# Lead-in reordered, both rows' queries side by side in the attention: a decoder layer on 8 cores

### Which function is being tuned?

```python
# state-space block: proj = x @ W_in.T, split in x and gate
x = silu(conv_b + sum_j conv_w[:, j] * shifted(x, j))
ts, Bm, Cm = split(x @ W_x.T)                  # each rms-normalized
dt = softplus(ts @ W_dt.T + b_dt)
state = state * exp(dt * A) + (dt * x) * B     # 1024 channels x 16 states, 64 steps
y = ((state . C) + x * D) * silu(gate)
x = layernorm(x + y @ W_out.T)
# cross-attention, 8 heads of 64; the "tokens" n are the 512 features, the channels the 64 positions
qh, kh, vh = Wq q, Wk k, Wv v
qh = softmax(qh over the 64 of a head) * 64 ** -0.5
kh = softmax(kh over n)
out = Wo (context @ qh) + bo, with context = kh @ vh.T
out = out / max(norm(out), 1e-12) * g * 8
x = layernorm(x + out)
# feed-forward: down(silu(gate(x)) * up(x)), 1792 wide, then residual and layernorm
```

### What does the change do?

In the lead-in, the gate projection is cut into 16 pieces of 256 columns and placed between the matmuls there, in place of two blocks of full width inside the scan loop. The first row's key maxima are taken from scores of one high part each, written to the four banks of the scan, ahead of the first scan; its other key steps and those of the second row come four steps earlier in the loop. GpSimd makes three diagonals and VectorE one, in place of two each. There are four decay buffers in place of three. The weights `wk` and the first row's context are loaded ahead of the gate's weights.

In the attention, `mt` has 64 columns for each row in place of 128 with half of them zero. The queries of both rows are issued back to back, on array rows 0 to 63 and 64 to 127, and the products of both rows alternate, on output partitions 0 to 63 and 64 to 127 of one bank. Between the last scan and the first query stand 14 matmuls of 512 columns whose output is not read.

```diff
 TILES = KC * BC
-DRING, SRING, PRING, QRING = 3, 4, 3, 4
-DRIVES = 3
+DRING, SRING, PRING, QRING = 4, 4, 3, 4
+DRIVES, ERING = 3, 4
 SUM_LAG, GATED_LAG, BACK_LAG, COPY_LAG, OUT_LAG = 2, 3, 6, 7, 8
 DT_GROUPS = [(0, 2), (2, 4), (4, 8)]
-WARM = 5
+WARM, QUERY_WARM = 5, 14
+PIECES = 2 * 2 * KC
 LN_EPS, RMS_EPS = 1e-5, 1e-6
...
-ATT = ["ucat"] + [f"{n}.{j}" for j in range(BC) for n in KEY_USES]
-
-
-READY_STEP, KEY_STEP = {0: 3, 1: 9}, {0: 5, 1: 18}
+ATT = ["ucat"] + [f"{n}.{j}" for j in range(BC) for n in KEY_USES if j > 0 or "key" not in n]
+
+
+READY_STEP, KEY_STEP = {1: 7}, {0: 1, 1: 14}
 KEY_PLAN = {
...
+        dt_ps = [prep_ps, y_ps, ssm_ps]
+        lead_ps = [bank[0], bank[1], bank[2], bank[3]]
 
         ident, ones = sb("ident", [P, P]), sb("ones", [P, P])
...
-        eq_t = sb("eq_t", [P, 2, KC, P])
+        eq_t = sb("eq_t", [P, ERING, KC, P])
...
-        q_ps = [bank[0], bank[1], bank[4]]
+        q_ps = [[bank[0], bank[1]], [bank[3], bank[4]]]
+        turn_ps, ao_ps = [bank[2], bank[5]], bank[6]
 
...
+            load("wk", wk_raw[:, :], wk)
+            load("ctx0", c2[0][:, :], ctx[0])
             for h in range(2):
                 load(f"wing{h}", wing[:, h, :, :], w_gate_half[h])
-            load("wk", wk_raw[:, :], wk)
-            load("ctx0", c2[0][:, :], ctx[0])
             load("ctx_t0", ctx1[0][:, :, 0:64], ctx_t[0])
             load("wv", wv_sb[:, :, :], wv)
...
                 load(f"c{g}", c_all[:, g * GS:(g + 1) * GS, :, :], c_mem[g * GS:(g + 1) * GS].partition_broadcast(P))
+            need(sp, "c0")
...
 
-            for b in range(BC):
-                diagonals(b, 0)
+            for b, g in ((0, 0), (1, 0), (1, 1)):
+                diagonals(b, g)
...
                 silu(p - 1)
+
+            def first_row_high():
+                act.wait_ge(const_done, 1)
+                act.activation(ones_r[:, :], ones[:, :], ACT.Copy).then_inc(ones_r_done, 1)
+                need(act, "wk")
+                act.activation(wk_hi[:, :], wk_raw[:, :], ACT.Copy).then_inc(wk_hi_done, 1)
+                need(act, "ctx0")
+                act.activation(cs[0][:, :], c2[0][:, :], ACT.Copy).then_inc(cs_hi, 1)
+
+            first_row_high()
             silu(PAIRS - 1)
             act.preload_act_table_set(LOG_EXP)
...
 
+            gate_exps(0)
             softplus(0)
             act.wait_ge(neg_done, 1)
             decays(0, 0)
@@ -529,15 +541,14 @@
                 if s // 2 + 2 < UNITS // BC:
                     decays(s // 2 + 2, s % 2)
                 if s == 0:
+                    gate_exps(1)
+                if s == 1:
+                    gate_sigmoids(0)
+                if s == 2:
                     softplus(2)
                 if s == 3:
-                    gate_exps(0)
-                if s == 4:
-                    gate_sigmoids(0)
+                    gate_sigmoids(1)
                 if s == 5:
-                    gate_exps(1)
-                if s == 6:
-                    gate_sigmoids(1)
                     act.wait_ge(const_done, 2)
                     copy_ucat()
                 for d in chunk_at(s, HIGH_STEP):
...
                 act.wait_ge(eq_t_full, t + 1)
-                if t >= 2:
-                    act.wait_ge(ao_full, t - 1)
-                act.activation(eq_t[:, t % 2, :, :], bank[2 + t % 2][:, :].rearrange("p (c t) -> p c t", c=KC),
+                if t >= ERING:
+                    act.wait_ge(ao_full, (t - ERING) // BC + 1)
+                act.activation(eq_t[:, t % ERING, :, :], turn_ps[t % 2][:, :].rearrange("p (c t) -> p c t", c=KC),
                                ACT.Copy).then_inc(eq_t_done, 1)
 
             def attention_out(c):
-                act.wait_ge(ao_full, BC * (c + 1))
+                act.wait_ge(ao_full, c + 1)
                 to = slice(c * P, (c + 1) * P)
-                act.activation(u2[:, to], att_ps[c % 2][:, 0:P], ACT.Identity, bias=bo_sb[:, :]).then_inc(u2_done, 1)
+                act.activation(u2[:, to], ao_ps[:, 0:P], ACT.Identity, bias=bo_sb[:, :]).then_inc(u2_done, 1)
                 act.wait_ge(u2_done, c + 1)
...
 
+            def key_maximum(held, c):
+                return dve.tensor_reduce(km[:, c:c + 1], held[:, :], AX_X, ALU.max)
+
+            def first_row_maximum(c):
+                dve.wait_ge(lead_full, c + 1)
+                key_maximum(lead_ps[c], c).then_inc(km_done, 1)
+
+            dve.wait_ge(wk_hi_done, 1)
+            dve.tensor_tensor(wk_lo[:, :], wk_raw[:, :], wk_hi[:, :].bitcast(F32), ALU.subtract).then_inc(wk_lo_done, 1)
+            dve.wait_ge(cs_hi, 1)
+            dve.tensor_tensor(cs[0][64:P, :], c2[0][64:P, :], cs[0][64:P, :].bitcast(F32),
+                              ALU.subtract).then_inc(cs_lo, 1)
             dve.wait_ge(rms_root, 1)
             dve.tensor_tensor(tst[0:RK, :], ssm_ps[0:RK, 0:P], rms[0:RK, :], ALU.mult).then_inc(tst_done, 1)
 
@@ -642,6 +665,7 @@
 
             dve.tensor_tensor(bcn[RK:64, :, :, :], both(ssm_ps[RK:64, 0:P]), both(rms[RK:64, :]),
                               ALU.mult).then_inc(bcn_done, 1)
+            first_row_maximum(0)
             dve.wait_ge(b_full, 1)
             held_b = ssm_ps[:, 2 * P:2 * P + BC * NS].rearrange("p (b n) -> p b n", b=BC)
             dve.tensor_copy(b_hi[:, :, :].bitcast(F32R), held_b).then_inc(b_hi_done, 1)
...
-                                          ALU.subtract).then_inc(wk_lo_done, 1)
                     dve.wait_ge(cs_hi, j + 1)
                     dve.tensor_tensor(cs[j][64:P, :], c2[j][64:P, :], cs[j][64:P, :].bitcast(F32),
                                       ALU.subtract).then_inc(cs_lo, 1)
                 if name == "key":
                     held, free = att_filled(dve, f"key{c}.{j}")
-                    if j > 0 and c == 0:
+                    if c == 0:
                         dve.wait_ge(nkm_done, j)
-                    dve.tensor_reduce(km[:, c:c + 1], held[:, :], AX_X, ALU.max).then_inc(free, 1)
+                    key_maximum(held, c).then_inc(free, 1)
                     if c == KC - 1:
                         att_read(dve, f"key{c}.{j}")
                         att_read(dve, f"key{c - 1}.{j}")
-                        if j > 0:
-                            dve.wait_ge(kdiag_done, j)
+                        dve.wait_ge(kdiag_done, j)
...
+                            out=mt[j][r:r + 64, 2 * c:2 * c + 2, :], in0=two[r:r + 64, :, r:r + 64],
                             scalar=DH ** -0.5, in1=rz[r:r + 64, 2 * c:2 * c + 2].unsqueeze(2).to_broadcast([64, 2, 64]),
                             op0=ALU.mult, op1=ALU.mult)
                     ins.then_inc(free, 1)
 
             softplus(0)
             dt_times_x(0)
+            gate_bound(0)
+            first_row_maximum(1)
+            du_low(0)
             dt_times_x(1)
-            du_low(0)
-            du_low(1)
+            first_row_maximum(2)
+            first_row_maximum(3)
+            dve.wait_ge(km_done, KC)
+            dve.tensor_scalar(nkm[:, :], km[:, :], -1.0, None, ALU.mult).then_inc(nkm_done, 1)
             scan(0)
             diagonals(0, 1)
+            du_low(1)
             scan(1)
             softplus(1)
-            diagonals(1, 1)
             for s in range(UNITS + GATED_LAG):
                 if 2 <= s < UNITS:
                     scan(s)
                 if s == 2:
+                    gate_bound(1)
+                if s == 3:
                     softplus(2)
-                if s == 3:
-                    gate_bound(0)
                 if s == 4:
                     gate_silu(0)
                 if s == 5:
-                    gate_bound(1)
-                if s == 6:
                     gate_silu(1)
                     dve.wait_ge(const_done, 2)
                 for d in chunk_at(s, LOW_STEP):
...
 
-            def project_gate(h):
-
-                need(pe, f"wing{h}")
-                pe.wait_ge(dt_done, h + 2)
-                for k in range(KC):
-                    mm = pe.matmul(att_ps[h][:, :], xt[:, k, :], wing[:, h, k, :], start=(k == 0), stop=(k == KC - 1))
-                mm.then_inc(gate_full, 1)
+            def gate_pieces(first, last):
+                for piece in range(first, last):
+                    h, half, k = piece // (2 * KC), piece // KC % 2, piece % KC
+                    if (half, k) == (0, 0):
+                        need(pe, f"wing{h}")
+                    cols = slice(256 * half, 256 * half + 256)
+                    mm = pe.matmul(att_ps[h][:, cols], xt[:, k, :], wing[:, h, k, cols], start=(k == 0),
+                                   stop=(k == KC - 1))
+                    if (half, k) == (1, KC - 1):
+                        mm.then_inc(gate_full, 1)
 
             def project_dt(n):
...
-                    pe.wait_ge(conv_step, PAIR_TAPS * PAIRS)
+                    pe.wait_ge(km_done, KC)
                 else:
                     pe.wait_ge(scan_done, u - DRIVES + 1)
                 if u % CHUNK == 0:
```

(102 more changed lines are left out.)

17 lines of the change are left out of this document (5 added, 12 removed).

### What does the profiler show before the change?

The page is one execution under the profiler, slowest core; times in us unless marked ns, Lnnn a source line. Parts: engine busy times, 40 slices in busy tenths (PEclk is TensorE's granted clock), DMA queues, the critical chain, the costliest instruction groups (busy, mean ns, idle before and its releaser), DMA issues.

```text
span 193.7 us, 2749 instructions; the slowest of 8 cores (189.9 to 193.7 us)
## 1 busy us (share of the span) xinstructions
PE 148.0 (76%) x674; PEld 103.0 (53%) x674; DVE 105.5 (54%) x196; ACT 91.1 (47%) x248; POOL 71.0 (37%) x91
## 2 busy tenths in 40 slices
PE   0398348659948489996959799659899879899960
PEld 0397136334536377665737457222467864788840
DVE  0037244790497596677796635139844635345542
ACT  2035538950972757875767501113425664234511
POOL 7102217385426139883819573120522600000000
PEclk9999755557996979999999999965556999999995
DMA  6999529944980000000000000899997000000001
GB/s 173 250 296 340 179 47 332 282 135 107 400 252 0 0 3 0 2 2 0 3 0 0 0 0 3 308 324 284 269 355 221 6 0 0 0 3 2 0 0 54
DMA packets 5067, 22.44 MB, mean 116 GB/s; under 512 B 1563, under 2 KB 1819, under 8 KB 3900
## 3 DMA queue, kind: packets, MB, share of 16 engines
q1 hardware_dynamic: 4044, 11.15, 18.8%
q0 software_dynamic: 864, 11.01, 18.0%
q10 hardware_dynamic: 144, 0.10, 0.2%
HBM read 21.99 MB, written 0.27 MB: 115 GB/s over the span
## 4 chain that ended last, share of the span: by engine, by line
PE 61%; DVE 15%; issue 9%; ACT 7%; DMA 3%; POOL 2%; DVEq 1%; ACTq 0%; SPq 0%; POOLq 0%
PE bank L1172 7%; PE bank L974 5%; DVE state L700 5%; PE bank L900 5%; PE bank L1129 4%; PE bank L1107 4%; PE bank L958 4%; PE bank L1037 4%; PE bank L989 3%; DMA win<-in_w_x_half 3%; PE bank L960 3%; PE bank L1115 3%; PE bank L917 3%; PE bank L1193 2%; ACT decay L470 2%
## 5 line engine op out<-in xcount | busy, mean ns | idle before, releaser
L360 POOL TENSOR_TENSOR prod<-state,c_all 128x512 f32<-128x512 f32 x32 | 41.7, 1323 | 26.2 <-DVE state L700 26.2
L470 ACT ACTIVATE decay<-dt,neg_a 128x126 f32<-128x126 f32 x128 | 40.0, 390 | 5.0 <-DVE state L700 3.6
L700 DVE TENSOR_TENSOR_SCAN state<-decay,bank 128x512 f32<-128x512 f32 x32 | 37.9, 1210 | 2.7 <-PE bank L960 2.2
L958 PE MATMUL bank<-diag_hi,du_t 128*128 128x512 f32 x32 | 18.3, 573 | 14.4 <-DVE state L700 10.5
L958 PEld LDWEIGHTS bank<-diag_hi,du_t 128*128 128x128 f32 x32 | 6.8, 214 | 21.1 <-issue 20.7
L974 PE MATMUL bank<-ident,prod 128*128 128x128 f32 x128 | 17.1, 278 | 0.2 <-POOL prod L360 0.2
L974 PEld LDWEIGHTS bank<-ident,prod 128*128 128x128 f32 x128 | 14.8, 142 | 3.2 <-issue 2.4
L900 PE MATMUL bank<-xt,win 128*128 128x128 f32 x64 | 9.5, 318 | 7.9 <-DMA win<-in_w_x_half 7.9
L1107 PE MATMUL bank<-wq_sb,x 64*128 64x512 f32 x16 | 13.1, 1103 | 2.9 <-DVE x L779 2.8
L398 POOL TENSOR_TENSOR eq<-xq,qr 128x512 f32<-128x512 f32 x8 | 8.3, 1041 | 18.9 <-DVE qr L811 15.5
L960 PE MATMUL bank<-diag_lo,du_t 128*128 128x512 f32 x32 | 14.3, 448 | 0.0
(11 more groups left out here) (161 smaller groups left out, 274.6 us busy)
## 6 DMA issues: line engine op xcount, KB each, us to landing
gw<-in_gate_w POOLq DMA_DIRECT2D x2, 1792.0 KB, 10.3
uw<-in_up_w POOLq DMA_DIRECT2D x2, 1792.0 KB, 11.6
dw<-in_down_w POOLq DMA_DIRECT2D x2, 1792.0 KB, 21.8
win<-in_w_x_half SPq DMA_DIRECT2D x4, 512.0 KB, 8.3
wing<-in_w_gate_half SPq DMA_DIRECT2D x2, 1024.0 KB, 13.9
wout<-in_w_out SPq DMA_DIRECT2D x1, 2048.0 KB, 13.2
c_all<-c_mem SPq DMA_DIRECT2D x2, 512.0 KB, 5.6
gs_bc<-in_gate_s SPq DMA_DIRECT2D x1, 896.0 KB, 16.4
```

The costliest lines, as they stand in the source:

```text
L360: pool.tensor_tensor(prod[:, u // BC % PRING, :, b, :], state[:, u % SRING, :, :], c_all[:, g * GS:(g + 1) * GS, b, :], ALU.mult).then_inc ...
L470: ins = act.activation(decay[:, q % DRING, :, n, 1:L], dt[:, d, :].rearrange("p (b l) -> p b l", b=BC)[:, :, 1:L], ACT.Exp, scale=neg_a[:, ...
L700: dve.tensor_tensor_scan(state[:, u % SRING, :, :].rearrange("p n l -> p (n l)"), decay[:, q % DRING, b, :, :].rearrange("p n l -> p (n l) ...
L958: pe.matmul(to, du_t[:, d % 4, b, :], diag_hi[:, b, states, :].rearrange("p n l -> p (n l)"), start=True, stop=False)
```

### What were the times without the change?

| what | value |
|---|---|
| time, median of 3 runs | 194.2 us (194.06 to 194.21) |
| the profiled execution's own time | 195.29 us |
| its span on the slowest core | 193.7 us |
| TensorE (PE) busy | 148.0 us, 76% |
| VectorE (DVE) busy | 105.5 us, 54% |
| ScalarE (ACT) busy | 91.1 us, 47% |
| GpSimd (POOL) busy | 71.0 us, 37% |
| TensorE busy between 60 and 100 us, in the scan | 34.07 of 40 us, PEclk 0.92 |
| TensorE idle before the first query (from 125.3 us) | 2.84 us |
| VectorE passes of an attention tile (L792, L798, L804, L811) | 675, 684, 676 and 194 ns |
| chain that ended last, by engine | PE 61%, DVE 15%, issue 9%, ACT 7% |

### What was predicted before the run?

The prediction took chains, not one busy engine, to bound the kernel, with TensorE nearly the limit later in the scan and at half clock in the attention. Sum: 194.2 - 8 - 4 = 182.2 us, range 177 to 188.5.

### What happened to the run time?

| kernel | median | runs |
|---|---|---|
| before | 194.2 us | 4 (194.06 to 194.51) |
| after | 181.05 us | 4 (179.59 to 181.78) |

The account below looks back on a forecast made before the run.

Parts of the forecast that it names:

- 8 us from the early scan: Early scan: units 1 to 6 cost 4.0 us each, the rest 2.4; moving gate projection and late key parts saves 8 us.
- 4 from the attention: Attention: pairing halves the query term, column pairing may halve the product, VectorE then sets the pace; 4 us less.
- should also raise the clock: Ahead of the scan: filling holes where TensorE was busy 1.83 of 4 us at clock 0.50 should raise its clock.
- The cost in the lead-in: Gate pieces stand ahead of mean, step-size and first drive matmuls, four key maxima before VectorE's first scan: 1 us lost.
- One microsecond won later: First row's key work leaves a stage where TensorE is busy 34.07 of 40 us: 1 us won.
- the 2.2 that their lengths add up to: Attention: VectorE sets the pace at 2.2 us a tile, three passes of 0.68 and one of 0.19.
- The gain of the product columns: Attention: column pairing may halve the product, which costs TensorE 1.91 us a tile at half clock.
- may keep the clock up a little: Before the first query: 14 warming matmuls fill the 2.84 us hole and may keep the clock up a little.
- may drop it again: Attention: the later wait for the first normalized tile may drop the clock again; no size given.
- The feed-forward stage is unchanged: Feed-forward stage: no change in time, so it adds no term to the sum.
- The way to the other side: Late or half-clock pieces delay scans 10 us, columns don't overlap, warming delays queries 3 us: 195 us; slower given 0.05.

### Why was the prediction right, and where it was not?

The forecast was 182.2 us, as 8 us from the early scan and 4 from the attention. Measured were 181.05 us. Each run below is the changed kernel with something put back. Its difference is taken from the ratios to the kernel before, which was timed again beside each group of runs; "the median core" is the median span of all cores over the runs, 191.4 us before and 177.5 after.

The main cause of the outcome is in two parts. One is that the gate projection and the key work both left the first eleven scan units: with both put back the kernel took 188.82 us, 7.0 us more, and the median core 8.8 more. The other is that in the attention TensorE, until then the full engine at half clock, does two rows' work side by side and hands the pace to VectorE: with the attention put back the kernel took 187.31 us, 6.0 us more, and the median core 6.2 more.

- **The sum came out partly by luck.** On the slowest core the first query came 6.5 us earlier, not 8, and the attention gave 7.1 us, not 4: the two errors cancel in part. On the median core it is 9.4 and 4.0 us.
- **Where the scan would gain.** The prediction read from the chain that units 1 to 6 cost 4.0 us each and the rest 2.4, and looked for the gain early. That is where most of it was: units 0 to 11 went from 36.0 to 26.5 us on the median core and from 35.9 to 27.8 on the slowest.
- **What it is made of.** The prediction gave the 8 us to the gate projection on the chain, together with the first row's high parts, as one sum of costs. With the gate alone back in the loop the kernel took 184.12 us, 2.6 more (median core 3.8); with the key work alone back, 182.21 us, 1.1 more (2.2); with both, 7.0 (8.8). In units 0 to 11 the two nearly add on the median core: 5.6 and 4.5 us alone, 11.2 together. They overlap in the lead-in, where the first scan came 1.2 us earlier with the gate back, 2.9 with the keys back, and 2.7 with both. With both back, ScalarE stood 4.89 us for the gate's matmuls, then did three copies for the keys ahead of the decays, VectorE did 1.78 us of key work ahead of unit 6, TensorE waited for VectorE's scan and came late to the value product, and ScalarE stood another 4.34 us for it. With the gate alone these two waits were 2.04 and 1.22 us. That one delay leads to the next is how the traces read; the runs show the sums.
- **Filling the holes of the lead-in "should also raise the clock".** It did. From 24 to 34 us TensorE's granted clock was 0.50 in the kernel before and 1.00 in the changed one, on all eight cores; with the gate projection alone back in the loop it was 0.50 again on all eight. What this alone is worth was not separated.
- **The cost in the lead-in, forecast at 1 us.** The first scan came 1.0 us later on the slowest core (36.4 against 35.3) and 0.5 on the median core, but as a difference of larger terms. With gate and keys both back in the loop it started at 33.3 us, with the keys alone at 33.8. So the moved work costs 3.0 us there, 2.6 of them with the keys (four maxima on VectorE stand ahead of the first scan), and the rest of the change in the lead-in wins 2.0.
- **One microsecond won later, from the first row's key work leaving a full stage.** It was there, but not on the slowest core. Units 11 to 31 took 46.5 to 46.6 us on every core before, and 45.1 to 45.2 on five cores after; the slowest core and two others took 46.8, with a stretch at half clock in it (on the slowest the clock was 0.57 from 86 to 90 us). With the key work back in the loop it was 46.5 to 46.7 us again on seven of eight cores, with the gate alone back 45.1 to 45.2 on seven of eight.
- **The attention, forecast at 4 us.** This term was mis-sized for the slowest core, where it measured 7.1 us by the traces (31.3 to 24.2 us) and 6.0 by the run, and it was counted without a sum behind it. The mechanism was as said: VectorE became the full engine, busy 3.00 of 3 us from 128 to 137 us, and finished a tile's passes every 1.86 us, not the 2.2 that their lengths add up to. What the prediction left out is how long the clock stays at half. It took the stage to be at half clock throughout, whatever the core. Before, TensorE stood at half clock for 13.7 us of the stage on most cores, which took 28.2 us, and for 20.1 us on the slowest two, which took 31.3; after, all eight took 24.1 to 24.2 us. So 4.0 us are the gain at the usual clock, and the 3.1 more on the slowest core go with its longer half clock. Behind the faster scan the old attention took 30.2 us on the median core, which is where the 6.0 come from.
- **The parts of the attention.** The gain of the product columns was put as "may": 16 products took 1.09 us side by side and 2.02 at full width, and undoing that alone made the stage 3.1 us longer on every core and the kernel 2.3. With each query on all 128 array rows, so that two could not run side by side, the stage took 0.8 us more (25.0) and the kernel 182.34 us, 0.7 more; without the warming 0.8 more on the median core and 182.27 us, by the ratios 0.1 more. The last two are within the uncertainty of the ratios. In the stage that is 4.7 us of single parts against 6.0 for the whole. What the other 1.3 us are, the order of the tiles and four buffers for the turned queries or the parts jointly, was not tried.
- **Warming "may keep the clock up a little", and the later wait "may drop it again".** Both happened. The clock was 1.00 over the first four queries and 0.50 from 128 to 134 us, behind a wait of 2.29 us. Without the warming the first four queries took 3.78 us in place of 1.99, and yet the ratio was 0.932 in place of 0.9313.
- **The feed-forward stage is unchanged.** 34.3 us from the warming matmuls to the end, before and after.
- **The way to the other side** was that weights would come late, that the columns would not overlap and that the warming would delay the queries. TensorE waited once for the gate's weights, 1.25 us; the columns did overlap; the last warming matmul ended and the queries began 3.1 us after the last output projection, with the warming as without it.

That two columns of the array overlap is also what the Trainium skill says in "TensorEngine Tiling (Array Packing)", under Key Properties: different tiles can execute their weight loads and matmuls in parallel. The trace agrees, with 1.09 us against 2.02.

### What carries over to other kernels?

Look at all cores before you divide a gain among stages. The slowest core is the metric, but before and after it is also a core whose clock stood at half for longest. Read on it alone, a gain of 1.4 us late in the scan is invisible, the attention's 4.0 us read as 7.1, and the gate and the keys, each 5.6 and 4.5 us of the early scan, read as 2.9 each. A long stretch on a chain can hold the work of several engines: take its parts away one by one and together, since here 3.8 and 2.2 us alone were 8.8 together. When an engine is near the limit at half clock, halving its terms may hand the pace to the next engine, and the stage then no longer grows when the clock stays low for longer; but what stands behind that engine's last pass still counts, as the products did with 3.1 us. Before moving work ahead of a loop, look at which engine does it just before the first iteration: the matmuls moved to the lead-in cost little, the key work with VectorE's four maxima 2.6 us.

### What did the runs show of the hardware?

- Doing more work kept TensorE's clock up, but bought nothing. With each query taken on all 128 array rows, half of its weights zero, TensorE took 3.67 us for the first four in place of 1.99, and its granted clock stayed at 1.00 up to the end of the attention on all eight cores; in the changed kernel it fell to 0.50 on the slowest core from 128 to 134 us, around waits of 2.29 and 1.96 us between short matmul groups. The stage took 25.0 us in place of 24.2 on every core, and the kernel 182.34 us, 0.7 more by the ratios. "TensorE: Matmul & The Clock Gate" of the Trainium skill says in Part 1 that activity releases the throttle; the two traces agree.
- The price of a half clock depends on which engine sets the pace. In the old attention, where TensorE was the full engine, the stage took 28.2 us with 13.7 us at half clock and 31.3 with 20.1. In the new one it took 24.2 us both on the core with 3.4 us at half clock and on those with 6.8.
- Moved to earlier places, one ahead of the first scan and one between two early scans, the same VectorE pass on `sg` took three times as long. First the kernel before, then the one after, in which GpSimd made diagonals or products at the same time; the columns are the shortest, median and longest length in ns:

```profile
L686 DVE TENSOR_SCALAR sg<-sg x2: 426/426/427, 48.8 to 54.8; 128x512 f32<-128x512 f32 x2
```

```profile
L710 DVE TENSOR_SCALAR sg<-sg x2: 1236/1248/1259, 30.1 to 42.0; 128x512 f32<-128x512 f32 x2
```

```profile
29.83 1.22 POOL L343 TENSOR_TENSOR diag_lo<-two_eyes,b_lo 128x512 fp32r<-128x512 f32 x1
...
41.69 2.69 POOL L365 TENSOR_TENSOR prod<-state,c_all 128x512 f32<-128x512 f32 x2
```

The two passes, at 30.1 and 42.0 us, each began while a GpSimd pass was under way, and ended 0.3 us after it. With the gate projection back in the loop both took 426 to 428 ns again, on all eight cores. That it is GpSimd's work which slows them was not isolated. The Trainium skill's page "SBUF — State Buffer", in "SBUF: two separate sides", says that GpSimd and some VectorE instructions (those in a mode that uses two ports, or with two inputs in SBUF) share one pair of ports as an exclusive lock, and that whichever starts first keeps it for its whole instruction; 426 against 1248 ns agree with that.
